# An attention and feed-forward layer on eight cores: where rows are normalised and transposed in a stage, and which unit transposes the early strips' probabilities

**Profiler page.** One profiled execution on the slowest core, in us unless ns is written; L12 is line 12 of the kernel. 1 busy time (PEld: TensorE's weight loads), 2 busy tenths in 40 slices (PEclk: granted clock), 3 DMA queues, 4 the chain that ended last, 5 costly groups with the idle time before them and its releaser, 6 DMA issues.

```text
span 1060.8 us, 15171 instructions; the slowest of 8 cores (1033.8 to 1060.8 us)
## 1 busy us (share of the span) xinstructions
PE 944.8 (89%) x4680; PEld 460.0 (43%) x4680; DVE 568.2 (54%) x927; ACT 314.4 (30%) x451; POOL 267.4 (25%) x359
## 2 busy tenths in 40 slices
PE   8877939569299999984999999999999999999998
PEld 7643414224044444442444444444444444444443
DVE  5554646738368667752244444545355555556544
ACT  4643722213033333521322213131313232222210
POOL 4111111202112222320001121213223343535450
PEclk9988979879699999996999999999999999999999
DMA  8876392856937533887899899999998999787612
GB/s 275 214 190 184 106 190 89 183 113 156 166 107 172 163 116 140 202 262 244 221 240 248 217 240 218 249 208 219 214 217 204 230 199 232 183 231 184 172 56 69
DMA packets 250127, 199.45 MB, mean 188 GB/s; under 512 B 158400, under 2 KB 222144, under 8 KB 248128
## 3 DMA queue, kind: packets, MB, share of 16 engines
q1 hardware_dynamic: 162512, 69.49, 31.9%
q10 hardware_dynamic: 68160, 62.92, 22.8%
q0 software_dynamic: 19376, 66.08, 20.5%
HBM read 106.96 MB, written 53.48 MB: 151 GB/s over the span
## 4 chain that ended last, share of the span: by engine, by line
PE 57%; DMA 14%; DVE 13%; SPq 11%; issue 3%; ACT 2%; DVEq 0%; ACTq 0%
PE pb L715 32%; PE pb L457 10%; SPq L293 10%; PE pb L767 9%; PE pb L394 4%; DMA pTa<-p 4%; DMA ln2T<-ln 3%; DVE rm L491 3%; DVE cmax L495 3%; DMA ln1Ta<-lnb 2%; DMA xe<-x 2%; DMA ln1Tb<-lnb 2%; DVE st L315 1%; DVE st L317 1%; DVE lnb L342 1%
## 5 line engine op out<-in xcount | busy, mean ns | idle before, releaser
L715 PE MATMUL pb<-f,pTa 128*128 128x512 bf16 x1024 | 230.4, 382 | 15.4 <-DMA pTa<-p 15.4
L457 PE MATMUL pb<-fT 128*128 128x512 bf16 (+3 forms) x1152 | 237.6, 363 | 1.7 <-ACT fT L404 1.7
L715 PE MATMUL pb<-f,pTb 128*128 128x512 bf16 x1024 | 227.5, 379 | 1.6 <-ACT er L483 1.6
L457 PEld LDWEIGHTS pb<-fT 128*128 128x128 bf16 x1152 | 110.4, 98 | 121.5 <-issue 4.6
L715 PEld LDWEIGHTS pb<-f,pTa 128*128 128x128 bf16 x1024 | 100.8, 100 | 130.5 <-issue 19.4
L715 PEld LDWEIGHTS pb<-f,pTb 128*128 128x128 bf16 x1024 | 100.0, 99 | 114.5 <-issue 1.7
L498 POOL DMA_DIRECT2D escr<-er x128 | 69.8, 546 | 265.4 <-ACT er L483 174.2
L727 DVE SCALAR_TENSOR_TENSOR o<-pb,st,xres 128x512 f32<-128x512 f32 x64 | 48.1, 751 | 155.2 <-PE pb L715 147.2
L767 PE MATMUL pb<-wqT,ln2T 128*128 128x512 bf16 x496 | 113.8, 383 | 9.6 <-DMA ln2T<-ln 9.6
L491 DVE TENSOR_REDUCE rm<-er 128x1 f32<-128x512 f32 (+2 forms) x128 | 81.5, 637 | 68.2 <-ACT er L483 58.2
L600 ACT ACTIVATE p<-eB,negm 128x3968 bf16<-128x3968 f32 (+30 forms) x31 | 62.1, 2002 | 175.8 <-DMA pTa<-p 89.4
(11 more groups left out here) (93 smaller groups left out, 620.4 us busy)
## 6 DMA issues: line engine op xcount, KB each, us to landing
escr<-er POOLq DMA_DIRECT2D x105, 256.0 KB, 2.7
xres<-x POOLq DMA_DIRECT2D x32, 512.0 KB, 8.5
out<-outb SPq DMA_DIRECT2D x31, 512.0 KB, 6.7
xb<-x POOLq DMA_DIRECT2D x24, 512.0 KB, 6.8
wst<-wt SPq DMA_DIRECT2D x8, 512.0 KB, 13.4
wst<-ft SPq DMA_DIRECT2D x8, 512.0 KB, 6.1
escr<-eB POOLq DMA_DIRECT2D x15, 256.0 KB, 2.6
eB<-escr ACTq DMA_DIRECT2D x2, 1920.0 KB, 13.1
```

The source lines that it names most:

```text
L457: inst = e.matmul(bk[:, 0:n], fT[:, h * S + I * P:h * S + (I + 1) * P], fT[:, h * S + c0:h * S + c0 + n], start=(h == 0), stop=(h == NH - 1))
L715: inst = e.matmul(bank[nb][:, :], pT[I % 2][:, j * P:(j + 1) * P], f_sb[:, j * D + nb * 512:j * D + (nb + 1) * 512], start=(pos == 0), sto ...
```

**Old kernel.**

| what | value |
|---|---|
| median of 3 runs | 1067.29 us (1062.25 to 1103.12) |
| profiled execution | 1062.36 us, span 1060.8 us (slowest core; cores 1033.8 to 1060.8) |
| TensorE busy | 944.8 us, 89% of the span |
| VectorE, ScalarE, GpSimd busy | 568.2, 314.4, 267.4 us |
| 0 to 125 us | TensorE busy 102.8 us |
| 125 to 290 us | TensorE busy 105.8 of 165 us; granted clock 0.80 to 230 us, 0.87 behind it |
| 290 to 400 us | TensorE busy 106.1 of 110 us, clock 0.98 |
| 400 to 560 us | TensorE busy 138.1 of 160 us, clock 0.94 |
| 560 to 1060 us | TensorE busy 492.0 of 500 us, clock 1.00 |
| `av` matmuls out of pTa | 1024 of 128x512, busy 230.4 us, mean 382 ns each |

**Task.**

```python
h = layernorm(x)
f = h @ W.T + b                                   # 4096 x 1024
e = f @ f.T + 0.01 * clip(|i - j|, 0, 10)         # 4096 x 4096
x1 = x + softmax(e) @ f
q = clip(round(weight / scale), -1, 1); scale = mean(|weight|)
out = x1 + layernorm(x1) @ (q * scale).T
```

**Change tried.** In stages 2 to 5 the rows' statistics stand in the first quarter of a stage, and normalisation and transpose at 0.40 to 0.64 of its items; `ftrans` stands behind them, at 0.72 to 0.97. In stages 0 and 1 the normalisation stands some items ahead of its TensorE transpose. All row loads go to the sync queue; from strip 20 on each stands right behind the transpose of four strips earlier. Of the probabilities, strip 30 is transposed by TensorE alone; strips 29 to 23 have 16 blocks transposed by DMA and the other 14 to 8 by TensorE, evicted by ScalarE; the blocks done by TensorE come ahead of the DMA's in `av`. Strips 22 to 0 stay as they were.

```diff
 def x_load(s):
     w = apply_tok.get(s - 8 if s < 12 else s - 4)
-    q, slot = (SP, sl_x[s]) if s < 8 else (POOL, sl_xp[s % 4])
-    x_tok[s] = q.dma(
-        slot, lambda e, w_: e.dma_start(
+    x_tok[s] = SP.dma(
+        sl_x[s if s < 8 else s % 4], lambda e, w_: e.dma_start(
         xbuf(s)[:, :], x_d[s * P:(s + 1) * P, :]), w)
...
 # ln_apply
-    elif 8 <= s < NST - 4:
+    elif 8 <= s < 16:
         x_load(s + 4)
...
 # xtrans, s >= 16, behind its tdma
+        if s < NST - 4:
+            x_load(s + 4)
...
+def ndma(I):
+    return 0 if I == NST - 2 else min(I + 1, 16 if I > 22 else NST)
+
 def ptrans(I):
-    n = (I + 1) * P
-    ptr_tok[I] = tdma(
-        sl_pt[I % 2], pT[I % 2][:, 0:n].rearrange(
-            "p (c x) -> p c x", x=P),
-        p_sb[:, 0:n], exp_tok[I], av_pe.get(I + 2))
+    n = ndma(I)
+    if n == 0:
+        return
+    t = tdma(sl_pt[I % 2], pT[I % 2][:, 0:n * P].rearrange(
+        "p (c x) -> p c x", x=P), p_sb[:, 0:n * P], exp_tok[I],
+        av_pe.get(I + 2))
...
+def ppacks(I):
+    return range((ndma(I) + 7) // 8, (I + 8) // 8)
+
+def ptrans_pe(I, g):
+    j0, j1 = 8 * g, min(8 * g + 8, I + 1)
+    tp, pT_tok[(I, g)] = tpack(
+        [p_sb[:, j * P:(j + 1) * P] for j in range(j0, j1)],
+        [exp_tok[I]], ACT, pT[I % 2][:, j0 * P:j1 * P], False,
+        [av_pe.get(I + 2)])
+    ptr_tok.setdefault(I, []).append(tp)
...
 # av
-    order = list(range(I + 1, NST)) + list(range(0, I + 1))
+    n = ndma(I)
+    order = [*range(I + 1, NST), *range(n, I + 1), *range(n)]
...
 # stage 0, the projections of chunk 1
-    if 1 <= i < 9 and i % 2:
-        ln_stats(8 + i // 2)
-    if i == 9:
-        ln_rs(8, 4)
-    if i >= 10:
-        ln_done(8 + i - 10)
-    if 2 <= i < 10:
-        ftrans(0, i - 2)
+    for fn in todo0.get(i, []):   # stats of 8 to 11 stand ahead of this loop; ln_rs 5,
+        fn()                      # apply 6 6 9 11, transpose 9 9 12 13
+    if i >= 6:
+        ftrans(0, i - 6)
...
 # stage(c)
+    if c == 1:
+        when = [0, 1, 2, 3, 5, 6, 7, 9, 10]
+        for k, i in enumerate((8, 9, 12, 13)):
+            at_slot(i, lambda k=k: xtrans(s0 + k))
+    else:
+        when = [int(n * v) for v in (0, .08, .16, .24, .33, .4, .48, .56, .64)]
     for k in range(4):
-        at_slot(1 + k * n // 9, lambda k=k: ln_stats(s0 + k))
-        at_slot(n // 2 + 2 + k * (n // 2 - 2) // 4, lambda k=k: ln_done(s0 + k))
-    at_slot(n // 2, lambda: ln_rs(s0, 4))
+        at_slot(when[k], lambda k=k: ln_stats(s0 + k))
+        at_slot(when[5 + k], lambda k=k: ln_apply(s0 + k))
+        if c > 1:
+            at_slot(when[5 + k], lambda k=k: xtrans(s0 + k))
+    at_slot(when[4], lambda: ln_rs(s0, 4))
...
     for h in range(NH):
-        at_slot(n * (h + 4) // 13 + 1, lambda h=h: ftrans(c, h))
+        at_slot(int(n * (.72 + .035 * h)), lambda h=h: ftrans(c, h))
...
 # second half, in the loop over I, nx = I - 1
+    if nx >= 0:
+        places = [(0, 8), (0, 14), (0, 20), (1, 4)]
+        if first:
+            places = [(0, 28), (1, 4), (1, 12), (1, 20)]
+        for i, g in enumerate(ppacks(nx)):
+            at_mark(*places[i], lambda g=g: ptrans_pe(nx, g))
```

More of the change, by code:

```diff
@@ L197, in build_nc @@
         sl_w = [Slot(mksem(f"dw{i}")) for i in range(NH)]
-        sl_xp = [Slot(mksem(f"dg{i}")) for i in range(4)]
         sl_wq = Slot(mksem("dq"))
@@ L602, in exp_row @@
                 scale=1.0, accum_out=lrow[:, I:I + 1]),
-                negm_tok[I], row_tok.get(I), ptr_tok.get(I + 1),
+                negm_tok[I], row_tok.get(I), *ptr_tok.get(I + 1, []),
                 *fT_free)
@@ L630, in ptrans31 @@
                 p31[:, c], exp_tok[(31, g)])
+        def ndma(I):
+            return 0 if I == NST - 2 else min(I + 1, 16 if I > 22 else NST)
         def ptrans(I):
-            n = (I + 1) * P
-            ptr_tok[I] = tdma(
-                sl_pt[I % 2], pT[I % 2][:, 0:n].rearrange(
-                    "p (c x) -> p c x", x=P),
-                p_sb[:, 0:n], exp_tok[I], av_pe.get(I + 2))
-            for g in range(npack(I)):
-                pT_tok[(I, g)] = ptr_tok[I]
+            n = ndma(I)
[4 more added lines that the diff above has]
+                av_pe.get(I + 2))
+            ptr_tok.setdefault(I, []).append(t)
+            for g in range((n + 7) // 8):
+                pT_tok[(I, g)] = t
+        def ppacks(I):
[7 more added lines that the diff above has]
+            ptr_tok.setdefault(I, []).append(tp)
         csum_tok = {}
@@ L945, in build_nc @@
         ln_done(7)
+        for k in range(4):
+            ln_stats(8 + k)
+        todo0 = {
+            0: [late[0]], 1: [late[1]], 5: [lambda: ln_rs(8, 4)],
+            6: [lambda: ln_apply(8), lambda: ln_apply(9)], 7: [late[2]],
+            9: [lambda: xtrans(8), lambda: xtrans(9), lambda: ln_apply(10)],
+            10: [late[3]], 11: [lambda: ln_apply(11)],
+            12: [lambda: xtrans(10)], 13: [lambda: xtrans(11)],
+        }
         for i, (u, h) in enumerate((
@@ L949, in build_nc @@
             fproj(1, h, u)
-            if i < 4:
-                late[i]()
-            if 1 <= i < 9 and i % 2:
-                ln_stats(8 + i // 2)
-            if i == 9:
-                ln_rs(8, 4)
-            if i >= 10:
-                ln_done(8 + i - 10)
-            if 2 <= i < 10:
-                ftrans(0, i - 2)
+            for fn in todo0.get(i, []):
+                fn()
+            if i >= 6:
+                ftrans(0, i - 6)
         def stage(c):
@@ L982, in stage @@
                 s0 = 4 * c + 8
-                for k in range(4):
-                    at_slot(1 + k * n // 9, lambda k=k: ln_stats(s0 + k))
-                    at_slot(n // 2 + 2 + k * (n // 2 - 2) // 4,
-                            lambda k=k: ln_done(s0 + k))
-                at_slot(n // 2, lambda: ln_rs(s0, 4))
+                if c == 1:
[3 more added lines that the diff above has]
+                else:
+                    when = [int(n * v) for v in (
+                        0, .08, .16, .24, .33, .4, .48, .56, .64)]
+                for k in range(4):
+                    at_slot(when[k], lambda k=k: ln_stats(s0 + k))
[3 more added lines that the diff above has]
+                at_slot(when[4], lambda: ln_rs(s0, 4))
             if c == 1:
@@ L1002, in stage @@
                 for h in range(NH):
-                    at_slot(n * (h + 4) // 13 + 1, lambda h=h: ftrans(c, h))
+                    at_slot(int(n * (.72 + .035 * h)),
+                            lambda h=h: ftrans(c, h))
             else:
```

**Predicted.** The prediction took TensorE to bound the kernel, losing time to waits in two places the change touches; its terms 45 + 6 + 12 + 3 + 2 - 9 = 59 us gave 1008 us, range 990 to 1037.

**After the run.** Run time went down by 6.4%.

The changed kernel takes 995.92 us (median of 4 runs, 992.13 to 996.28) against 1064.77 us for the kernel before beside it: a ratio of 0.936, 95% interval 0.931 to 0.941. Faster, by 66 to 69 us.

A forecast was written before the change was run, and what follows sets the result against it.

The forecast's parts named there:

- I expect 45 of the 61.4 us to go: Projections' waits for DMA-transposed rows, 125 to 290 us: earlier row transposes with f's behind them remove 45 of 61.4 us.
- in stage 2, the tightest: Stage 2: some wait for transposed rows stays, as four transposes need about 19 us and 21 are left.
- the rival: Row loads between row transposes on one in-order queue: 34 us per chain, about 1050 us; within 2% had chance 0.09.
- Fewer pauses raise the granted clock a little: I count 2 us: TensorE's granted clock of 0.80 to 0.87 rises a little with fewer pauses: 2 us gained.
- perhaps 6 of 17.3 us: Stages 0 and 1: normalising some items ahead of TensorE's own transposes removes perhaps 6 of 17.3 us.
- Strip 30's wait ... goes nearly whole, say 12, and of the later waits for ln2T I count 3; TensorE pays ... 9 us: Probabilities' transposes: 12 of strip 30's 15.4 us wait and 3 of ln2T's go; 108 more TensorE transposes cost 9.

**Why the prediction was right, and where it was mis-sized.**

The forecast was 1008 us with a range of 990 to 1037; 995.9 us was measured. Direction and main mechanism were right; the terms were not.

**The main cause.** TensorE used to stand still at the beginning of stages 3, 4 and 5, since the rows of the next chunk were not yet transposed: 48.6 us in the mean of the cores (61.4 on the slowest). After the change it is 3.6. That is 45.0 of the 63.2 us by which the first half became shorter; 8.7 are waits of TensorE's own row transposes in stages 0 and 1, 13.0 are less busy time for the same matmuls (4.5 of them because two cores of the kernel before ran at 0.88 and 0.89 of the clock), and 3.9 went to longer waits for ScalarE's evictions (3.6 to 7.5). The second half became no shorter.

Experiments divide the 63.2 us, by the start of the first av matmul: 451.3 us before; 423.2 with rows and f's transposes both put back to their old places, but the loads on the sync queue and stages 0 and 1 as changed (1025.6 us in all); 393.6 with f's transposes alone put back (391.8 without two cores at a lower clock; 1003.4 in all); 388.1 with the whole change. So the early rows are worth 29.6 to 31.4 us, f's transposes behind them 3.7 to 5.5 (9.7 while the rows are late: 413.5 with the rows alone put back), and the loads' queue with stages 0 and 1 the other 28.1.

Of these 28.1 the traces show 11.5 as a shorter wait for transposed rows (48.6 to 37.1), 9.3 as a shorter wait of TensorE's own row transposes (17.6 to 8.3), and the rest as TensorE's busy time (376.9 to 369.7). The 9.3 belong to the places in stages 0 and 1, as that wait stayed at 8.0 us with the loads alone put back on GpSimd's queue. With these put back the first av started 13.5 us later and the kernel took 1007.6 us; beside late rows they were not put back alone, so their share of the other 19 us is not shown.

The chains of four row transposes show what each part does. On core 0, the start of the chain and the time from its first issue to the projection that waited for it, in us (each row between the first and the last is the changed kernel with what it names put back):

| | stage 2 | stage 3 | stage 4 |
|---|---|---|---|
| before | 133.3, 24.9 | 192.4, 30.1 | 255.3, 36.6 |
| rows late, f between | 119.4, 18.9 | 172.9, 22.9 | 229.4, 26.3 |
| rows late, f behind | 121.0, 15.1 | 169.3, 18.8 | 221.3, 21.2 |
| rows early, f between | 113.1, 17.5 | 157.3, 20.1 | not waited for |
| the change | 112.8, 15.4 | 154.1, 20.1 | not waited for |

The loads' queue (with stages 0 and 1 as changed) shortens a chain by 6 to 10 us, f's transposes behind the rows by up to 5, and the earlier place gives it a start before the stage's end that hides it.

**Step by step.**
- *"I expect 45 of the 61.4 us to go"*: 45.0 went in the mean of the cores (48.6 to 3.6), 56.6 on the core whose rows the sum used. So the hit is partly luck: the 16 us held back "in stage 2, the tightest" had no row behind them, since by the forecast's own sum the chain needs 19 us there and has 21. In the trace it needed 15.4 and left a wait of 0.9. The 19 came from two landings of 8.7 us, the median of the kernel before on that core (6.0 to 8.7 by core), with the loads beside them: with the loads on the sync queue it was 5.6 us, with them put back on GpSimd's 6.9. The Trainium skill, in "DMA: Bandwidth & Descriptors", section "Queues, rings and completion order", says that each DMA engine takes turns between the queues that have work, a packet at a time; landings of 5.6 against 6.9 us agree with that. The gain was the row transposes' alone: f's transposes landed in 5.2 us in the change and in 4.6 with the loads put back.
- *The loads on the sync queue*: the forecast knew them only as a danger (a load between two transposes would stretch the chain to 34 us). The four transposes and the loads between them went through in 15.4 us in stage 2, and putting the loads back cost 13.5 us. This term was missing, and with the wrong sign in the rival, whose own terms also come to some 1040 us and not 1050 (of the 61.4 us of waits 27 stay, 12, 3 and 2 come on top, 24 are paid).
- *"Fewer pauses raise the granted clock a little: I count 2 us"*: on core 0 TensorE was busy for 374.2 us up to the first av before the change, at a granted clock of 0.91, and for 363.8 us after it, at 0.98, for the same matmuls: about 10 us less (8.5 in the mean, without the two cores of the kernel before that ran at 0.88 and 0.89). Each pause of 17 to 21 us was followed by matmuls at half pace (eight in 3.57 us instead of 1.89, at a granted clock of 0.50 behind the first two pauses: the lower of the two levels, 1.2 instead of 2.4 GHz). The Trainium skill says in "TensorE: Matmul & The Clock Gate", section "What's actually happening", that an idle array falls to 1.2 GHz; the trace agrees.
- *Stages 0 and 1, "perhaps 6 of 17.3 us"*: 8.7 us, from 17.6 to 8.9 in the mean. With the loads alone put back on GpSimd it was 8.0, so this is the new place alone.
- *"Strip 30's wait ... goes nearly whole, say 12, and of the later waits for ln2T I count 3; TensorE pays ... 9 us"*: this step failed. It gave +6 and measured 0 (597.0 us before and after; with that half alone put back it was 599.9, and the kernel took 994.1 and 994.7 us). The wait for pTa went (16.3 us), but the waits for ln2T rose by 10.5 us, 7.0 to 17.5, instead of falling by 3: the feed-forward of strip 31 is now wanted 33 us after the first av instead of 47 (core 0), and its transpose is still in flight. Before, that transpose was issued behind one of p on the queue and landed 3.1 us later; now it takes 17.3. The transposes on TensorE cost less than assumed, 0.45 us for eight, so about 6 us for 108; 16.3 - 10.5 - 6 is 0, and TensorE's idle time there fell by 5.8 us while its busy time rose by 5.7.

The chain of waits of the changed kernel, core 0, shows the new wait: one strip of ln2, normalised at 416.5 us, landed 17.3 us later, and the feed-forward behind it begins at the lower clock (6.51 us for 16 matmuls that took 3.40 one strip on):

```profile
416.53 0.82 DVE ln L767
417.42 17.27 DMA ln2T<-ln
434.69 0.24 issue
434.94 6.51 PE pb L785 x16
...
456.40 3.40 PE pb L785 x15
```

So the forecast came out 12 us high. In the mean of the cores the gain is 63 us where it counted 59: 11 more from the busy time and 3 more from stages 0 and 1, against 6 less from the second half and 4 for waits on ScalarE's evictions, which it did not count. Another 3 us are the slowest cores, which lie 66.5 us apart where the means lie 63.2, and 5 are its starting point, 1067.29 us, against 1062.36 in the profiled execution. That errors of opposite sign left the sum so near is luck.

**What to carry to other kernels.**

When a stage ends in a wait for a short chain of transfers, compare two numbers from the timeline: how long the chain takes, and how long before the stage's end it begins; both can be moved, and the costs nearly added here (35.1 us for both put back, 25.4 and 5.5 for each alone). Take the chain's length from a place where nothing else shares its engines, since a median landing holds the neighbours that the change may remove. And follow a removed wait to the next buffer on the same path: here 16 us for one transpose came back as 10 us for the next one and 6 us of work.

**What the runs showed of the hardware that was not expected.**

A DMA transpose of one strip, 128 x 1024, landed in 3.0 us at best and took 17.3 us at the beginning of the changed kernel's second half, where score rows, weights, rows of x and probabilities move at once. With 512 KB row loads in order between them on the same queue, the row transposes landed sooner (medians of 4.7 to 5.6 us by core) than with the loads beside them on another queue (5.9 to 6.9); f's transposes did not (4.6 to 5.6 against 4.1 to 4.6). Eight TensorE transposes of 128 x 128 in a row took 0.45 us, 0.056 us each, a quarter of the 0.22 us that each record shows; in the chain of waits of the changed kernel, core 0:

```profile
400.49 0.45 PE pt L276 x8
```
